# A causal attention layer on eight cores: trimmed last chunk, earlier bound, paired state increments, projections in one piece

## The edit

Four parts. The last unit of a group in the own block holds the two chunks on the diagonal; the second has only 128 valid queries, and now only these are computed and exponentiated, set right behind the first chunk. The fourth projection of the second block moves from unit 9 to unit 8. The increments of two neighbouring groups are made by one set of products with 128 columns and 128 weights instead of two sets of 64, once both differences are there; VectorE adds them in two operations as before. The projections of the later blocks that were split over two units (`s`/`S`, `f`/`F`) are done whole in the unit of the second half.

```diff
-    ... (7, "S", (1, 2)), (9, "S", (1, 3)), (10, "B", (1,))])
+    ... (7, "S", (1, 2)), (8, "S", (1, 3)), (10, "B", (1,))])
-    add(q, [(0, "f", (1, 0)), (1, "F", (1, 0)), (3, "f", (1, 1)), (4, "F", (1, 1))] + ...
+    add(q, [(1, "F", (1, 0)), (4, "F", (1, 1))] + ...
-    add(q + 1, [(0, "X", (2, 1)), (1, "s", (2, 0)), (2, "S", (2, 0)), (4, "s", (2, 1)), (5, "S", (2, 1))])
-    add(q + 2, [(0, "s", (2, 2)), (1, "S", (2, 2)), (2, "s", (2, 3)), (4, "S", (2, 3))])
+    add(q + 1, [(0, "X", (2, 1)), (2, "S", (2, 0)), (5, "S", (2, 1))])
+    add(q + 2, [(1, "S", (2, 2)), (4, "S", (2, 3))])
     # the fourth block likewise; its last projection is at unit 9 instead of 9 and 10
-            add(q + 1, [(3, "T", (q,)), (5, "G", (q,))])
+            add(q + 1, [(3, "T", (q,))] + [(5, "G", (q,))] * (q % 2))
-            add(q + 1, [(3, "T", (q,)), (6, "G", (q,))])
+            add(q + 1, [(3, "T", (q,))] + [(6, "G", (q,))] * (q % 2))
...
             if PACK[q] > 1:
-                return [(k * LEN[q], PACK[q] * u + k) for k in range(PACK[q])]
+                return [(k * (P if u == UNITS[q] - 1 else LEN[q]), PACK[q] * u + k) for k in range(PACK[q])]
...
-                    t0, t1 = 0, PACK[q] * LEN[q]
-                    if PACK[q] == 1:
-                        t0 = min(at + first_query(q, chunk) for at, chunk in chunks_of(q, u))
+                    t0 = min(at + first_query(q, chunk) for at, chunk in chunks_of(q, u))
+                    t1 = max(at + LEN[q] for at, chunk in chunks_of(q, u))
...
-                        t0 = first_query(q, chunk) if PACK[q] == 1 else 0
+                        t0 = first_query(q, chunk)
...
+                        if name == "G":
+                            for c in range(TPB):
+                                both = epair[:, :, c * HG * PAD:(c + 1) * HG * PAD].rearrange("p o (j d) -> p o j d", d=PAD)[:, :, :, 0:D]
+                                last = nc.tensor.matmul(bank[:, 0:2 * CG], kan[:, n % 2, c, (q % NG - 1) * CG:(q % NG + 1) * CG], both,
+                                                        start=(c == 0), stop=(c == TPB - 1), skip_group_check=True)
```

More of the change, by code:

```diff
@@ L40 @@
 VROW = H * VW + PAD - VW
+EPART = TPB * HG * PAD + D
 NT = 3
@@ L122, in schedule @@
     add(0, [(u, "F", (0, u)) for u in range(2)] + [(1 + i // 2, "R", (0, i)) for i in range(TPB)])
-    add(0, [(3, "X", (1, 0)), (3, "X", (1, 1)), (4, "S", (1, 0)), (5, "S", (1, 1)), (7, "S", (1, 2)), (9, "S", (1, 3)), (10, "B", (1,))])
+    add(0, [(3, "X", (1, 0)), (3, "X", (1, 1)), (4, "S", (1, 0)), (5, "S", (1, 1)), (7, "S", (1, 2)), (8, "S", (1, 3)), (10, "B", (1,))])
     q = NG
-    add(q, [(0, "f", (1, 0)), (1, "F", (1, 0)), (3, "f", (1, 1)), (4, "F", (1, 1))] + [(4 + i, "R", (1, i)) for i in range(TPB)])
+    add(q, [(1, "F", (1, 0)), (4, "F", (1, 1))] + [(4 + i, "R", (1, i)) for i in range(TPB)])
     add(q, [(i, "L", (2, i)) for i in range(3)])
     add(q, [(6, "X", (2, 0))])
-    add(q + 1, [(0, "X", (2, 1)), (1, "s", (2, 0)), (2, "S", (2, 0)), (4, "s", (2, 1)), (5, "S", (2, 1))])
-    add(q + 2, [(0, "s", (2, 2)), (1, "S", (2, 2)), (2, "s", (2, 3)), (4, "S", (2, 3))])
+    add(q + 1, [(0, "X", (2, 1)), (2, "S", (2, 0)), (5, "S", (2, 1))])
+    add(q + 2, [(1, "S", (2, 2)), (4, "S", (2, 3))])
     add(q + 3, [(2, "B", (2,))])
     q = 2 * NG
-    add(q, [(0, "f", (2, 0)), (1, "F", (2, 0)), (2, "f", (2, 1)), (4, "F", (2, 1))] + [(4 + i, "R", (2, i)) for i in range(TPB)])
+    add(q, [(1, "F", (2, 0)), (4, "F", (2, 1))] + [(4 + i, "R", (2, i)) for i in range(TPB)])
     add(q, [(i, "L", (3, i)) for i in range(3)] + [(10, "X", (3, 0))])
-    add(q + 1, [(0, "X", (3, 1)), (1, "s", (3, 0)), (2, "S", (3, 0)), (4, "s", (3, 1)), (5, "S", (3, 1)), (7, "s", (3, 2)), (8, "S", (3, 2)), (9, "s", (3, 3)), (10, "S", (3, 3))])
-    add(q + 2, [(0, "f", (3, 0)), (1, "F", (3, 0)), (2, "f", (3, 1)), (4, "F", (3, 1)), (5, "B", (3,))] + [(4 + u, "R", (3, u)) for u in range(TPB)])
+    add(q + 1, [(0, "X", (3, 1)), (2, "S", (3, 0)), (5, "S", (3, 1)), (7, "S", (3, 2)), (9, "S", (3, 3))])
+    add(q + 2, [(1, "F", (3, 0)), (4, "F", (3, 1)), (5, "B", (3,))] + [(4 + u, "R", (3, u)) for u in range(TPB)])
     add(q + 3, [(0, "K", (0,)), (1, "V", (0,)), (2, "K", (1,)), (4, "V", (1,))])
@@ L243, in layer @@
         y = sb("y_padded", [P, 2, TPB, HG, PAD], F32)
-        e = sb("e_padded", [P, 2, TPB, HG, PAD], F32)
+        epair = sb("e_padded", [P, 2, EPART], F32)
+        eflat = epair[:].rearrange("p o s -> p (o s)")
+        e = eflat[:, 0:2 * (EPART - D)].rearrange("p (o i j d) -> p o i j d", o=2, j=HG, d=PAD)
         run = sb("state", [P, NG, CG], F32)
@@ L553, in next_minus_y @@
                     if q > 1:
-                        step_up(pool, "G" if q - 2 < OWN_Q else "Y", q - 2)
+                        step_up(pool, "G" if q - 2 < OWN_Q else "Y", (q - 2) | 1 if q - 2 < OWN_Q else q - 2)
                     nc.gpsimd.tensor_tensor(e[:, q % 2, 0:k, :, place(q)], vnext[:, q % 2, 0:k].rearrange("p i (j d) -> p i j d", d=D), y[:, q % 2, 0:k, :, place(q)], ALU.subtract).then_inc(e_ready, 1)
@@ L567, in hidden_parts @@
                     nc.gpsimd.tensor_tensor(hl[:, m], h[:, m], hh[:, m], ALU.subtract).then_inc(hl_odd if m % 2 else hl_even, 1)
-                for k, (tile, value) in enumerate(((va, 1.0), (e, 0.0), (y, 0.0), (mcols, 0.0), (gm, 0.0), (run, 0.0))):
+                for k, (tile, value) in enumerate(((va, 1.0), (epair, 0.0), (y, 0.0), (mcols, 0.0), (gm, 0.0), (run, 0.0))):
                     at_least(pool, pads, k)
@@ L850, in added @@
                 def added(q):
-                    g = q % NG
                     bank, done, use = taken("G", q)
[L853 to L856, removed]
+                    for p in (q - 1, q):
+                        sums = bank[half_of(p), p % 2 * CG:(p % 2 + 1) * CG]
+                        mine = run[half_of(p), p % NG]
+                        last = nc.vector.tensor_copy(mine, sums) if q < NG else nc.vector.tensor_tensor(mine, mine, sums, ALU.add)
+                    last.then_inc(done, 1)
                 def chunk_states(q):
@@ L1242, in step @@
                     elif name == "S":
-                        last = projection(bank, *args, range(KT) if args[0] < 2 else [1])
+                        last = projection(bank, *args, range(KT))
                     elif name == "F":
-                        last = tokens(bank, *args, range(2) if args[0] == 0 else [1])
+                        last = tokens(bank, *args, range(2))
                     elif name == "B":
@@ L1260, in step @@
                         pe.wait_ge(kan_ready, TPB * n + TPB)
-                        for r, chunks in enumerate([TPB] if name == "G" else range(1, CPH + (q < GROUPS - NG))):
+                        if name == "G":
[3 more added lines that the diff above has]
+                                                        start=(c == 0), stop=(c == TPB - 1), skip_group_check=True)
+                        for r, chunks in enumerate([] if name == "G" else range(1, CPH + (q < GROUPS - NG))):
                             for c in range(chunks):
```

## What the kernel has to compute

```python
qk = x @ W_attn; q, k = split(qk); v = heads(x)        # B=2, T=2048, C=256, 16 heads of d=16
y  = softmax(causal(q k^T / sqrt(d))) v
e  = v[1:] - y[:-1]
qa = -leaky_relu(-q[1:] * scale, 0.02)
ka = sigmoid(0.02 * (x[:-1] @ W_k2) * scale)
y2 = tril(qa ka^T) e                                   # linear attention, no softmax
out = y @ W_proj + y2 @ W_proj
# the layer: x += layernorm(attn(layernorm(x))); x += layernorm(ffn(layernorm(x)))
# ffn: silu(x Wg) * (x Wu), then Wd, hidden 768
```

## Baseline

| | before |
|---|---|
| measured, median of 3 | 384.21 us |
| the profiled execution's own time | 384.6 us |
| its span on the slowest core | 382.9 us |
| TensorE busy | 354.5 us, 93% |
| ScalarE busy | 298.9 us, 78% |
| VectorE, GpSimd busy | 160.2 us, 88.7 us |
| the chain that ended last | TensorE 78%, ScalarE 9%, issue 6%, VectorE 6% |

### Profiler output for the unedited kernel

How to read it: one execution, slowest core, us unless ns; L and a number is a source line. 1 busy time by engine, 2 the same in 40 slices (tenths; PEclk the granted TensorE clock), 3 DMA queues, 4 the chain that set the end, 5 groups by cost and what they waited for, 6 DMA issues and landing times.

```text
span 382.9 us, 9027 instructions; the slowest of 8 cores (379.5 to 382.9 us)
## 1 busy us (share of the span) xinstructions
PE 354.5 (93%) x3544; PEld 150.9 (39%) x3544; DVE 160.2 (42%) x456; ACT 298.9 (78%) x346; POOL 88.7 (23%) x186
## 2 busy tenths in 40 slices
PE   6879989999999999999999999999999999997982
PEld 2434334433323322233222345445454555544461
DVE  4686546453525225462070122222125644442735
ACT  2479767888899998889999998989988897793040
POOL 7305450512222040020302232210200132202010
PEclk9999998999999999999999999999999999999988
DMA  7856787215321201352042625021000000000000
GB/s 178 133 174 163 205 205 162 73 44 130 98 50 41 84 0 43 84 137 58 0 161 53 168 56 175 15 43 50 2 9 3 9 3 9 2 29 2 1 0 32
DMA packets 35398, 27.56 MB, mean 72 GB/s; under 512 B 11129, under 2 KB 34426, under 8 KB 35346
## 3 DMA queue, kind: packets, MB, share of 16 engines
q1 hardware_dynamic: 35354, 26.96, 27.9%
HBM read 16.46 MB, written 10.49 MB: 70 GB/s over the span
## 4 chain that ended last, share of the span: by engine, by line
PE 78%; ACT 9%; issue 6%; DVE 6%; POOL 0%; DVEq 0%; ACTq 0%; POOLq 0%
PE o_ps L1115 30%; PE s_ps L1098 20%; ACT probs L607 7%; PE aux_ps L1155 6%; PE s_ps L1313 3%; PE aux_ps L1264 3%; PE aux_ps L1255 2%; PE aux_ps L1167 2%; PE aux_ps L1185 2%; PE aux_ps L1306 1%; PE s_ps L1185 1%; PE aux_ps L1175 1%; PE aux_ps L1178 1%; PE aux_ps L1284 1%; PE aux_ps L1241 1%
## 5 line engine op out<-in xcount | busy, mean ns | idle before, releaser
L607 ACT ACTIVATE probs<-s_ps 128x1024 f32<-128x1024 f32 (+1 forms) x288 | 272.4, 990 | 36.6 <-PE s_ps L1098 32.0
L1115 PE MATMUL o_ps<-probs,v_and_one 128*32 128x256 f32 (+3 forms) x1728 | 147.7, 444 | 0.4 <-POOL probs L547 0.4
L1098 PE MATMUL s_ps<-q_stack,k_stack 52*128 52x256 f16 (+3 forms) x864 | 109.6, 306 | 10.4 <-ACT probs L607 6.8
L1098 PEld LDWEIGHTS s_ps<-q_stack,k_stack 52*128 52x128 f16 x864 | 31.8, 93 | 122.3 <-ACT probs L607 63.5
L547 POOL TENSOR_SCALAR_AFFINE_SELECT probs<-probs 128x256 f32<-128x256 f32 x128 | 50.1, 409 | 120.4 <-ACT probs L607 120.3
L1115 PEld LDWEIGHTS o_ps<-probs,v_and_one 128*32 128x32 f32 x1728 | 41.5, 109 | 43.4 <-issue 28.1
L556 POOL TENSOR_TENSOR e_padded<-v_next,y_padded 128x256 f32<-128x256 f32 (+1 forms) x20 | 12.7, 633 | 122.7 <-DVE y_padded L848 119.5
L1155 PE MATMUL aux_ps<-xn_t_parts,w_parts 128*128 128x512 f16 x96 | 24.6, 381 | 1.3 <-DVE xn_t_parts L975 1.0
L833 DVE COPY o_t<-o_ps 128x512 f32<-128x512 f32 (+1 forms) x20 | 11.6, 582 | 23.6 <-PE o_ps L1115 23.4
L741 DVE TENSOR_SCALAR parts_sb<-aux_ps 128x512 f16<-128x512 f32 x10 | 6.9, 692 | 32.6 <-PE aux_ps L1155 23.8
L840 DVE TENSOR_SCALAR inv_sum<-aux_ps 128x16 f32<-128x16 f32 (+1 forms) x20 | 3.4, 171 | 34.7 <-PE aux_ps L1255 34.7
(11 more groups left out here) (158 smaller groups left out, 307.2 us busy)
## 6 DMA issues: line engine op xcount, KB each, us to landing
parts_dram<-parts_sb SPq DMA_DIRECT2D x20, 256.0 KB, 2.6
k_stack<-parts_dram SPq DMA_DIRECT2D x14, 192.0 KB, 3.8
q_stack<-parts_dram SPq DMA_DIRECT2D x14, 192.0 KB, 4.3
parts_dram<-parts_sb SPq DMA_DIRECT2D x20, 128.0 KB, 3.4
x_block<-in_x SPq DMA_DIRECT2D x4, 512.0 KB, 6.3
xn_dram<-xn_block SPq DMA_DIRECT2D x4, 512.0 KB, 4.3
v_next<-xn_dram SPq DMA_DIRECT2D x12, 128.0 KB, 3.1
ka_stack<-parts_dram SPq DMA_DIRECT2D x4, 192.0 KB, 4.1
```

The costliest lines, as they stand in the source:

```text
L607: nc.scalar.activation(pr[:, unit % PRING, half, :, t0:t1], s_ps[:, 2 * half:2 * half + 2, t0:t1], ACT.Exp, scale=exp_scale).then_inc(prob ...
L1098: last = nc.tensor.matmul(s_ps[:, 2 * half + odd, at + t0:at + LEN[q]], ks[of, pair, chunk * P:(chunk + 1) * P], qs[of, pair, OFF[q] + t0: ...
L1115: last = nc.tensor.matmul(o_ps[PAD * j:PAD * (j + 1), q % 2, t0:LEN[q]], va[:, chunk, v0:v0 + PAD], pr[:, unit % PRING, j // 2, j % 2, at ...
```

## On the chip

Faster: a run takes 0.87% less time than it did.

The changed kernel takes 380.89 us (median of 20 runs) against 384.29 us for the kernel before, a ratio of 0.9913 with a 95% interval of 0.9889 to 0.9937. That is 3.4 us less, where 7.2 had been forecast, and 0.4 us above the range.

A forecast was written before the change was run, and what follows sets the result against it. It took TensorE and ScalarE as nearly balanced, a cut counting fully only on the engine late in that unit. 2.8 + 3.0 + 1.2 + 0.3 = 7.3 us off 384.2 gave 377.0 us, range 373.5 to 380.5.

The forecast's parts named there:

- the trim of the own block's last units: Last units of eight groups: ScalarE, the later engine, saves 3.4 us on shorter exponentials; counted as 2.8 us.
- the joined projections: 14 joined pairs: each returns 0.10 us, ScalarE's 2.05 us of exponentials covering the 1.40 us piece; 1.2 us.
- the paired increments: Increments' 96 instructions, 9.0 us, become 48 with twice the columns and weights; taken as 0.3 us saved.
- The first block: TensorE's waits for peak product, flag and increments shrink about 2 us, and most clock loss returns; counted as 3.0 us.
- Counting on the clock to come back: First block: granted clock 0.95 of full over 57 to 83 us loses 1.3 us; most should come back.
- The pairing's own price: Each double-size increment instruction costs between equal and double price, saving 4.5 to 0 us.
- The strongest case to the slow side: Joined projections starve ScalarE, 14 x 0.65 = 9.1 us, ending at 385.9 us; no chance of its own given.

The follow-up runs named there:

- the sooner bound: Kernel before with only the fourth projection of the second block at unit 8 instead of 9: 381.96 us, ratio 0.993 (0.990 to 0.996).
- bound and trim: Kernel before with the fourth projection at unit 8 and the last chunk's scores and exponentials trimmed, without pairing or joining: 381.36 us, ratio 0.990.

## Looking back

### Why the prediction was wrong

The direction was right and the size was not: 7.3 us forecast, 3.4 us measured. The step that failed is the trim of the own block's last units, forecast at 2.8 us because ScalarE was taken for the later engine there: TensorE is the later one, and the trim returned 1.07 us. A second step failed as well: the joined projections and the paired increments were added to the rest at 1.5 us, and on top of the other two parts they returned 0.14 us. The main cause of the gain that came is the sooner bound: with that edit alone the kernel took 381.96 us against 384.45 us, 2.5 us less (1.5 to 3.8 by the interval of the ratio), and with bound and trim together 381.36 us, which its few executions do not tell from the whole change.

The small sizes are read from the traces, as distances between VectorE's copies of the groups' outputs, one copy per group, groups 0 to 19. A core at full clock is one whose granted clock was 1.00 all through the stretch.

- **The first block, forecast 3.0 us: right in mechanism and nearly in size.** TensorE had waited for the peak product (1.0 us) and for the flag (0.7 us). With the fourth projection one unit earlier both waits are gone, which saves 1.53 us between the copies of groups 0 and 3 on a core at full clock and 2.56 us in the mean of the eight cores of that execution. The difference is chance by core: in the kernel before, four of eight cores took over 1 us more than the least there (23.79 to 25.96 us against 22.14), with everything changed none did. On all four the granted clock had fallen to 0.50 for part of this stretch, the lower of the two levels (1.2 of 2.4 GHz), on three of them right behind these waits and on one behind a wait of 1.5 us ahead of the increment of group 0. The page "TensorE: Matmul & The Clock Gate" of the Trainium skill, Part 1, lists 1.2 and 2.4 GHz as the clock's two states, and the trace agrees. Counting on the clock to come back was not safe: with bound and trim alone one core still fell to 0.73 over 54 to 60 us, its first stretch taking 23.71 us.

- **The trim, forecast 2.8 us: the step that failed.** It said that ScalarE is the later engine in the last units, so that the 0.21 us saved on each of 16 exponentials would count. Trimming only TensorE's scores and leaving the exponentials at 1024 elements gave the same 14.95 us per group as the full trim, from 15.06; only in the last group did the shorter exponentials bring 0.2 us. So TensorE is the later engine there. Its scores' 0.11 us in each of eight groups and the 0.2 us at the end make up the 1.07 us of the whole trim; with the trim alone the kernel took 382.79 us against 384.45 us. The chain of the changed kernel shows it (start us, us):

```profile
248.10 0.64 PE aux_ps L1180 x4
248.74 0.57 PE aux_ps L1183 x16
249.31 0.27 PE s_ps L1103 x4
249.58 1.00 PE o_ps L1120 x16
250.59 0.27 PE s_ps L1103 x4
250.86 0.64 PE aux_ps L1294 x4
251.50 0.33 PE s_ps L1103 x4
251.82 1.00 PE o_ps L1120 x16
252.82 0.34 PE s_ps L1103 x4
...
254.11 1.03 ACT probs L611
```

  Products and steps of TensorE follow each other without a gap through the trimmed unit; its scores went from 0.32 to 0.27 us a half, twice 0.05 us, which is the 0.11. The one exponential on the chain is of 1.03 us, two units later, untrimmed, and the one just before it had started when TensorE's scores were done. The clue was in the trace before, at the very exponentials that were to shrink (here those of group 14; in brackets ScalarE's idle time and what ended it):

```profile
252.52 1.02 ACT L607 ACTIVATE probs<-s_ps 128x1024 f32<-128x1024 f32 x1 [0.52 <-PE s_ps L1098]
...
253.85 1.99 ACT L607 ACTIVATE probs<-s_ps 128x1024 f32<-128x1024 f32 x2 [0.30 <-PE s_ps L1098]
```

  ScalarE stood idle before both, until TensorE's scores came. After the change the same two and the one behind them read:

```profile
249.63 0.81 ACT L611 ACTIVATE probs<-s_ps 128x768 f32<-128x768 f32 x1 [0.46 <-PE s_ps L1103]
...
250.90 0.81 ACT L611 ACTIVATE probs<-s_ps 128x768 f32<-128x768 f32 x1 [0.46 <-PE s_ps L1103]
...
251.87 1.02 ACT L611 ACTIVATE probs<-s_ps 128x1024 f32<-128x1024 f32 x1 [0.16 <-PE s_ps L1103]
```

  ScalarE got its time back as idle time. Between the copies of groups 12 and 19 it worked 2.75 us less with the whole trim than with the scores alone trimmed and stood idle 2.3 us longer before its exponentials. The page "Perfetto Trace Analysis" of the Trainium skill, Identifying the Most-Contended Engine, names the engine with the highest occupancy as the one to improve first, though it judges TensorE by other measures than its busy time. By busy time the trace agrees: TensorE led with 66.16 against ScalarE's 62.36 of 69 us in the own block's first stretch, and cutting ScalarE there returned nothing. The page's next section, Optimization Strategy, asks for an engine's gaps and the semaphore that ends them, and the idle times of 0.52 and 0.30 us above are such gaps.

- **The joined projections, forecast 1.2 us, and the paired increments, forecast 0.3 us: right each alone in sign, nearly nothing together.** Whole projections alone save 0.57 us between the copies of groups 0 and 12, pairing alone 0.55 us. On top of bound and trim the two together save 0.14 us on a core at full clock. The projections' term was taken as a sum of TensorE's own cuts, 14 times 0.10 us; but what TensorE leaves out in a stretch where ScalarE is about as late, it waits for. On a core at full clock TensorE's waits for exponentials are 6.8 us in 17 places before and with bound and trim, 6.8 us in 18 with pairing alone, 7.1 us in 17 with whole projections alone and 8.4 us in 21 with everything, and ScalarE's exponentials went from 7.0 to 9.4% of the chain. About 1 us is missing (the parts add to 1.53 + 1.07 + 0.57 + 0.55 = 3.72 us, the whole gives 2.73 us on the least core). That these waits are its cause is read from the trace and was not tried by itself.

- **The pairing's own price was bounded rightly.** Two sets of 64 columns took 0.61 us each of the chain, one set of 128 columns 1.09 us: 0.13 us less per pair.

- **The strongest case to the slow side did not come:** whole projections did not starve ScalarE to 14 times 0.65 us; with them alone the kernel took 383.64 us, no slower than the 384.45 us before. The 385.9 us forecast for that case does not add up either: 376.9 + 9.1 us is 386.0, and 387.2 when the joins' own 1.2 us is taken out too.

On a core at full clock bound and trim are worth 1.53 + 1.07 = 2.60 us by themselves and 2.59 us in one kernel, and joins and pairing bring it to 2.73 us. The rest of the 3.4 us goes with stretches at the lower clock, which is argued from the traces and not shown by a run of its own. In the first block four cores of eight had one before and none after. Behind the last copy, in work that the change leaves alone, there is a second such place: cores whose clock fell to 0.50 there for a while between 361 and 370 us and rose again needed 33.8 to 34.1 us to their end, the others 32.1 to 32.5 us. Four of eight cores of the kernel before were among the longer ones, none of the changed kernel, but again four with the sooner bound alone, so one execution of each does not tell whether the change has a part in it. Over all executions that the ratios count, the mean span of a core is steadier: 380.6 us before (44 executions), 378.9 with the sooner bound alone (10), 379.6 with the trim alone (10), 377.8 with both (3) and 377.25 with everything (18). By this measure joins and pairing may bring some 0.5 us to the mean core, more than the 0.14 us of a core at full clock; where it comes from stays open.

### What to carry to other kernels

Before a saving on an engine is counted, look at what ended that engine's idle time around the very instructions that get shorter: if it waits for another engine's product there, the cut turns into idle time, however busy the engine is in the stretch. Two cheap runs tell it: one with the cut on one engine alone, one with the cut on both. Where two engines are nearly level, cuts of one do not add up, so price the second one after the first is in; and a wait that stops a whole pipeline for a scalar decision is worth a step's move by one unit.

### What the runs showed of the hardware

The distances of the same copies agree to 0.03 us between nearly all cores of a kernel from the second block on (15.06 us per group in the own block on all eight cores of the kernel before), so the trace settles effects of 0.1 us for which the times' intervals, some 0.6% wide, are no use. Doubling both the columns and the weights of an f32 product (64 to 128) took a set of four from 0.61 to 1.09 us, 1.8 times. The drop of the granted clock behind short waits came on some cores of one execution and not on others: in the kernel before all eight had waits of 1.0 us and of 0.7 to 0.9 us within 3 us, yet over 57 to 60 us the clock was 0.50 on one core and 1.00 on another, and four of the eight had a drop in that block.
